# A second PSUM buffer for the pair-MLP scores, and a new order of TensorE's work in it

### What is the reference?

```python
h = jnp.einsum('bsd,fd->bsf', xn, W1)                                # f = 128
pair = jax.nn.relu(h[:, :, None, :] - h[:, None, :, :] + b1)         # every i, j
pair = jax.nn.relu(jnp.einsum('bijf,gf->bijg', pair, W2) + b2)       # g = 64
sim = jnp.einsum('bijg,og->bijo', pair, W3)[..., 0] + b3[0]
sim = sim.at[:, diag, diag].set(0.0)
_, top_idx = jax.lax.top_k(sim, k_sparse)                            # 204 of 2048
```

### What does the change do?

`psPP` gets two buffers of 1024 columns, one for each `jh`, and is freed before the selection that follows a group of four blocks, where another PSUM tile is taken. In a step TensorE is given the eight W2 matmuls of both `jh` first and then the four W3 matmuls; the evictions wait for the mark of their own `jh`. `p1a` and `p1b` of step t wait for the last W2 matmul of step t-2 instead of its last W3 matmul. The condition on the waits between GpSimd's own instructions is also rewritten; `CHAIN_WAITS` is True in both kernels.

```diff
-                        if CHAIN_WAITS and h.chain_val is not None and h.chain_val > 1:
+                        if (CHAIN_WAITS or pname == "gp") and \
+                                h.chain_val is not None and h.chain_val > 1:
...
-                psPP = pstk.enter_context(nc.psum_tensor(f"psPP{sb}", [128, 1024], F32))
                 psSM = pstk.enter_context(nc.psum_tensor(f"psSM{sb}", [128, 2048], F32))
+                ppstk = ExitStack()
+                psPP = ppstk.enter_context(nc.psum_tensor(f"psPP{sb}", [128, 2, 1024], F32))
...
                         if t >= 2:
-                            sTc.wait(sc, relu_marks[t - 2][1])
-                            sTc.wait(ve, relu_marks[t - 2][1])
+                            sTc.wait(sc, relu_marks[t - 2])
+                            sTc.wait(ve, relu_marks[t - 2])
...
                         for jh in range(2):
-                            pp = psPP[:, :]
+                            pp = psPP[:, jh, :]
                             j0 = 1024 * jh
...
                                 te.matmul(pp[64:128, js], w2t[:, 1, :], pb_[:, jsrc],
                                           start=True, stop=True, tile_position=(0, 64))
-                            m_ = sTc.tinc()
-                            if jh == 0:
-                                w2m = m_
-                            sTc.wait(sc)
-                            sSc.inc(sc.activation(rp2[:, jh, :], pp[:, :], AF.Relu,
-                                                  bias=smalls[:, 1:2]))
+                            jh_marks.append(sTc.tinc())
+                        for jh in range(2):
+                            j0 = 1024 * jh
+                            sTc.wait(sc, jh_marks[jh])
+                            sSc.inc(sc.activation(rp2[:, jh, :], psPP[:, jh, :],
+                                                  AF.Relu, bias=smalls[:, 1:2]))
                             sSc.wait(te)
...
                                 te.matmul(psSM[:, jsim], w3s[:, t, :], rp2[:, jh, js],
                                           start=(t == 0), stop=(t == 63))
-                        relu_marks.append((w2m, sTc.tinc()))
+                        sTc.tinc()
+                        relu_marks.append(jh_marks[1])
...
+                ppstk.close()
```

More of the change, by code:

```diff
@@ L153, in flush, with runner @@
                 csem = chain_sems.get(proxy.name)
-                def runner(e, q=q, csem=csem):
+                def runner(e, q=q, csem=csem, pname=proxy.name):
                     for attr, a, kw, h in q:
-                        if CHAIN_WAITS and h.chain_val is not None and h.chain_val > 1:
+                        if (CHAIN_WAITS or pname == "gp") and \
+                                h.chain_val is not None and h.chain_val > 1:
                             e.wait_ge(csem, h.chain_val - 1)
@@ L693, in build_program @@
                         sSc.wait(te); sVc.wait(te)
-                        w2m = None
+                        jh_marks = []
                         for jh in range(2):
-                            pp = psPP[:, :]
+                            pp = psPP[:, jh, :]
                             j0 = 1024 * jh
```

### What did one profiled run look like?

One profiled execution on the slowest core, in us unless ns is written; L12 is line 12 of the kernel. 1 busy time (PEld: TensorE's weight loads), 2 busy tenths in 40 slices (PEclk: granted clock), 3 DMA queues, 4 the chain that ended last, 5 costly groups with the idle time before them and its releaser, 6 DMA issues.

```text
span 28680.8 us, 137923 instructions; the slowest of 8 cores (28286.2 to 28680.8 us)
## 1 busy us (share of the span) xinstructions
PE 13537.7 (47%) x41831; PEld 3384.2 (12%) x41831; DVE 4239.0 (15%) x6108; ACT 6205.0 (22%) x5277; POOL 436.3 (2%) x818
## 2 busy tenths in 40 slices
PE   2004542445424455244552447566665374445665
PEld 0000000000000000000000002122222031111221
DVE  2000014110041100411004130000000111111000
ACT  0004551245512455124551200000000001110000
POOL 1110000000000000000000000000000010000000
PEclk7555555555555555555555559897878595557989
DMA  6540000000000000000000013232232120002332
GB/s 122 101 77 7 0 0 0 1 0 0 0 0 1 0 0 0 0 1 0 0 0 0 1 44 106 85 94 85 81 87 76 42 52 8 8 8 78 95 100 82
DMA packets 1336246, 1035.82 MB, mean 36 GB/s; under 512 B 194214, under 2 KB 1234854, under 8 KB 1319142
## 3 DMA queue, kind: packets, MB, share of 16 engines
q1 hardware_dynamic: 1252874, 790.47, 9.4%
q0 software_dynamic: 82656, 236.52, 4.8%
HBM read 993.09 MB, written 159.38 MB: 40 GB/s over the span
## 4 chain that ended last, share of the span: by engine, by line
PE 40%; ACT 21%; DMA 17%; DVE 12%; issue 8%; SPq 1%; DVEq 1%; ACTq 1%; POOL 0%; POOLq 0%
ACT rp L159 8%; PE psPP L159 7%; ACT p1a L159 7%; DMA dtsf<-dn 6%; PE psGf L159 5%; DVE wts L159 5%; PE psSC L159 5%; PE psUf L159 5%; PE psAO L159 4%; ACT wts L159 4%; PE psSM L159 4%; DMA cbuf<-fgupT 3%; PE psDf L159 3%; DMA cbuf<-fdnT 2%; PE psQ L159 2%
## 5 line engine op out<-in xcount | busy, mean ns | idle before, releaser
L159 PE MATMUL psPP<-p1a,w2t 128*64 128x512 bf16 x4096 | 2144.9, 628 | 2891.0 <-ACT p1a L159 2837.0
L159 PE MATMUL psSM<-rp,w3s 128*128 128x512 bf16 x4096 | 2071.1, 608 | 2907.3 <-ACT rp L159 2907.3
L159 ACT ACTIVATE rp<-psPP,smalls 128x1024 bf16<-128x1024 f32 x2048 | 2279.7, 1113 | 3941.2 <-PE psPP L159 3941.2
L159 ACT ACTIVATE p1a<-hT,Hb 128x2048 bf16<-128x2048 bf16 x1024 | 2051.0, 2003 | 1845.7 <-POOLq L159 1748.4
L159 PE MATMUL psDf<-hbuff,dtsf 128*128 128x512 bf16 x6144 | 1680.5, 402 | 1538.8 <-DMA dtsf<-dn 1519.2
L159 PE MATMUL psPP<-p1b,w2t 128*64 128x512 bf16 x4096 | 2172.2, 634 | 0.0
L159 PE MATMUL psAO<-wts,vhat 128*3 128x512 bf16 x2048 | 1034.8, 608 | 2343.1 <-DVE wts L159 2343.1
L159 ACT ACTIVATE wts<-psSC,bdca 128x1024 bf16<-128x1024 f32 x1024 | 1139.7, 1113 | 4493.2 <-PE psSC L159 4493.2
L159 PE MATMUL psGf<-xnff,wgsf 128*128 128x512 bf16 x6144 | 1540.7, 409 | 1196.9 <-DVE hbuff L159 691.3
L159 DVE TENSOR_SCALAR p1b<-hT,Hb 128x2048 bf16<-128x2048 bf16 x1024 | 771.0, 753 | 8923.2 <-PE psSM L159 7285.3
L159 ACT ACTIVATE stmpf<-psGf 128x512 bf16<-128x512 f32 x384 | 229.3, 597 | 5976.6 <-PE psUf L159 5976.6
(11 more groups left out here) (189 smaller groups left out, 6282.4 us busy)
## 6 DMA issues: line engine op xcount, KB each, us to landing
wgsf<-gup SPq DMA_DIRECT2D x3072, 64.0 KB, 2.0
wusf<-gup SPq DMA_DIRECT2D x3072, 64.0 KB, 2.0
dtsf<-dn SPq DMA_DIRECT2D x1536, 128.0 KB, 2.3
cbuf<-fgupT POOLq DMA_DIRECT2D x128, 512.0 KB, 8.4
gup<-cbuf POOLq DMA_DIRECT2D x128, 512.0 KB, 4.2
cbuf<-fdnT POOLq DMA_DIRECT2D x128, 256.0 KB, 5.1
dn<-cbuf POOLq DMA_DIRECT2D x128, 256.0 KB, 2.9
was<-bWattn POOLq DMA_DIRECT2D x192, 128.0 KB, 6.0
```

Of the source, the lines that this page charges most:

```text
L159: inst = getattr(e, attr)(*a, **kw)
```

### How fast was the old version?

| | us |
|---|---|
| time, median of 2 runs | 28767.61 (28766.57 to 28768.65) |
| time of the profiled execution | 28682.4 |
| span of its slowest core (core 2) | 28680.8 |
| spans of the other cores | 28286.2 to 28659.5 |
| PE busy in the span | 13537.7 (47%) |
| ACT busy in the span | 6205.0 (22%) |
| DVE busy in the span | 4239.0 (15%) |
| mean granted TensorE clock, cores 0 to 3 and 4 to 7 | 0.622 and 0.630 to 0.631 of full speed |

### Faster or slower?

Change in run time: -8.2%.

| | before | after |
|---|---|---|
| time, median of all runs, us | 28724.47 (10 runs, 28496.27 to 28968.67) | 26455.31 (11 runs, 26155.66 to 26895.9) |
| ratio after : before | | 0.9184, 95% interval 0.9147 to 0.9221 |
| time of the profiled execution, us | 28682.4 | 26224.58 |
| span of its slowest core, us | 28680.8 (core 2) | 26223.0 (core 4) |
| mean granted TensorE clock | 0.622 to 0.631 | 0.647 to 0.652 |

The ratio leaves disturbed runs out and the medians do not, so the two differ a little. 28724.47 x (1 - 0.9184) = 2344 us were saved, with the interval 2238 to 2450 us.

A forecast was written before the change was run, and what follows sets the result against it. The prediction took ScalarE's own order (p1a, two evictions) to bound each pair MLP step: 28767.6 - 1024 x 2.21 (2263) = 26505 us. A small lean towards a faster TensorE clock gave 26470 us, range 26100 to 26600.

The forecast's parts named there:

- The chain of a step: Pair MLP: ScalarE's p1a and two evictions become the chain; a step shrinks from 8.09 to about 5.88 us.
- the second half is there when the first eviction ends: Pair MLP, psPP: the second half, 1.22 us like the first, ends about when the 1.11 us eviction does.
- buffer and order belong together: Pair MLP: two buffers, second half written straight behind the first; of 2.31 us idle about 0.1 stays.
- the other parts do nothing: Outside the psPP handover: the rewritten GpSimd condition changes nothing; no gain was assigned to earlier p1a and p1b marks.
- The clock: Pair MLP: denser steps may lift TensorE from 1.2 to 2.4 GHz for a part, up to 0.6 ms more.
- The sum: Pair MLP: 2.21 us times 1024 steps is 2263 us, taking 28767.6 to 26505 us.
- The rival, that evictions slow down while TensorE writes the neighbouring banks: Pair MLP: two evictions at double length add 2.2 us a step, back to 28780 us; within 2% had 0.03.

### Why was the prediction right?

The main cause, outright: in each of 1024 steps ScalarE stood idle for 2.31 us between its two evictions, because TensorE wrote the second half of `psPP` (the products with W2; the scores themselves add up in `psSM`) only after the first eviction and after two W3 matmuls. The change took that wait away, and nothing else came in its place. ScalarE's idle time before evictions fell from 3941.2 to 1632.6 us, by 2308.6 us, and the stage that holds the pair MLP became 2309 to 2314 us shorter on the four cores compared. The ratio of the times is 0.9184 (0.9147 to 0.9221), 2344 us of 28724.

- **The chain of a step, and that 2.21 of its 8.09 us go.** The prediction had 5.88 us for the new step; the trace shows 5.88. ScalarE's list of p1a and two evictions is the chain now (2.00 + 1.11 + 1.11 us), with the wait of 1.47 us for the first half and a gap of about 0.1 us between two instructions.
- **That the second half is there when the first eviction ends.** Its last pair of matmuls starts at 3009.02, 0.04 us after the 1.11 us eviction has begun, and takes 0.63 us. The prediction allowed 1.22 us for the second half behind the first, which only just sufficed; in fact one pair of matmuls starts 0.40 to 0.43 us after the other. The first half's eviction began 0.81 us after its last pair (3008.17 to 3008.98); at the same distance the second half is ready at 3009.83, and its eviction begins at 3010.19, so about 0.4 us is to spare.
- **That buffer and order belong together.** The prediction gave the gain to the second buffer and to the matmuls written straight behind each other. With the second buffer alone and TensorE's old order the kernel took 28668.77 us, ratio 0.9986 (0.9956 to 1.0016): nothing. With the new order and one buffer it took 27653.4 us, ratio 0.9642, and 1043 us less in the stage. The second buffer on top of the order brought the other 13315.9 - 12045.4 = 1270 us there. In the kernel before, the first eviction ends at 3010.56 + 1.11 = 3011.67 us and the second begins at 3013.98; between them TensorE starts these:

```profile
3011.82 1.01 PE L159 MATMUL psSM<-rp,w3s 128*128 128x512 bf16 x2 [1.41 <-ACT rp L159]
...
3012.76 0.64 PE L159 MATMUL psPP<-p1a,w2t 128*64 128x512 bf16 x1
```

  So the wait was 0.15 us until TensorE started, 0.94 us of W3 matmuls and 1.22 us of W2 matmuls up to the eviction; the order takes out the W3 part, the buffer puts the W2 part under the eviction.
- **That the other parts do nothing.** With p1a and p1b held back again until the last W3 matmul of two steps before, the kernel took 26339.83 us, ratio 0.918 (0.9141 to 0.9219), and a step 5.88 us. The rewritten GpSimd condition leaves GpSimd the same list of instructions, 818 in both profiles.
- **The clock.** The prediction allowed up to 0.6 ms for a TensorE clock that rises, and took 35 us of it into the forecast. It rose in single steps. The busy times of core 2 by stretch (PE, PEld, DVE, ACT, POOL, then granted clock, DMA share and GB/s), three steps in a row:

```profile
3617.11:3622.99 5.88, 3.94 (x12) 0.90 (x12) 0.75 (x1) 4.23 (x4) 0.00 (x0) 0.52 0.01 3
3622.99:3628.43 5.44, 2.24 (x12) 0.70 (x12) 0.75 (x1) 4.23 (x4) 0.00 (x0) 1.00 0.00 0
3628.43:3634.31 5.88, 3.52 (x12) 0.89 (x12) 0.75 (x1) 4.23 (x4) 0.00 (x0) 0.60 0.00 0
```

  The step at the full clock took 5.44 us, and its first eviction waited less, as the timeline shows:

```profile
3625.24 0.38 PE L160 MATMUL psPP<-p1a,w2t 128*64 128x512 bf16 x1 [1.61 <-ACT p1a L160]
...
3626.01 2.32 ACT L160 ACTIVATE rp<-psPP,smalls 128x1024 bf16<-128x1024 f32 x2 [1.02 <-PE psPP L160]
```

  The first half took 0.77 us from its first matmul to its eviction (3625.24 to 3626.01), where it takes 1.22 us at 0.50. So a step at the full clock gains 1.47 - 1.02 = 0.45 us, not the 0.6 us that were the bound. Counted by the starts of p1a, 73 to 76 of the 1024 steps of the four cores compared were such steps, 75 x 0.45 = 34 us. That this is nearly the 35 us of the forecast is luck: the prediction gave no working for how often the clock would rise.
- **The sum.** The prediction's 1024 x 2.21 us are 2263 us. The step of 8.09 us from which it was read was a shade short: of the old steps of core 2, 965 took 8.10 us on average, so that 2.22 us go and 1024 x 2.22 = 2273 us. With the 34 us that is 2307 of the 2314 us that core 2 lost in the stage. Most of the rest are steps 0.28 us longer than the others, of which core 2 had 40 before (8.38 us) and 25 after (6.16 us): 4 us.
- **The rival, that evictions slow down while TensorE writes the neighbouring banks.** It did not happen: 1113 ns before, 1114 ns after.

The forecast of 26470 us lies 15 us from the median of 26455 us. That closeness is partly luck: the later stages, which the change does not touch, differ by up to 249 us between cores and executions. The gain is the fairer test: the forecast took 28767.6 - 26470 = 2298 us off, against 2344 us (2238 to 2450) by the ratio.

### What carries over to other kernels?

When two engines hand a buffer back and forth, look in the timeline at the wait before the consumer's second turn and split it into what the producer does in it: each part is removed by its own means, here foreign work by the order (0.94 us of a step) and the producer's own time by a second buffer (1.2 us). A second buffer brings nothing as long as the producer's list has a wait for the consumer ahead of the work that would fill it: the buffer alone measured 0.9986 of the time before. Once the idle time is gone, the chain is the busiest engine's own list, and what is left to gain is there or in the one wait that the list's order still forces (1.47 us a step here).

### What did the runs show of the hardware?

- With the second buffer alone, in TensorE's old order, matmuls that needed nothing stood still behind matmuls that waited for an eviction, with a free buffer to write: ScalarE's wait before the second eviction stayed at 2.31 us, and its idle time before evictions at 3940.6 us, against 3941.2 in the kernel before.
- TensorE's clock stayed at 0.50 of full speed through the old steps, where TensorE was busy for half of the time with no pause over 1.42 us within a step, and in most of the new ones (3.93 us busy of 5.88). In the pair stage of the changed kernel it went to 1.00 for a single step here and there and fell back in the next. The Trainium skill, page "TensorE: Matmul & The Clock Gate", section "What's actually happening", has two levels of this clock, 1.2 and 2.4 GHz; the stretches at 0.50 and 1.00 agree. The 0.60 of the step after the fast one above is a mean of the two: its first two W3 matmuls still took 0.59 us (at 3628.48), its last two 1.01 us (at 3633.15).
- In the kernel before, the part that holds the projection and the first feed-forward layer, 12877 matmuls, took 6349.8 us on one core and 6116.9 us on another of the same execution, at mean clocks of 0.80 and 0.84; in it the first core had stretches at 0.81 of full speed, such as 80 us from 19740 us on, where the second stood at 1.00. TensorE was busy 3654.2 and 3391.6 us for the same matmuls. A difference of 233 us that no edit made is a tenth of this change's gain; the stage that the change touches repeated within 4 us on the four cores compared, in either kernel.
